# Cross-attention and a mixture of experts on one core: scores, attention and norms of two batches listed in another order

## Chip, core and metric

One core of a Trainium2 chip. The metric is the device time of one execution in microseconds (us), lower is better. Five engines work side by side, each taking its own instructions strictly in the order in which they are listed: TensorE (PE: matrix products and transposes), VectorE (DVE), ScalarE (ACT), GpSimd (POOL) and SyncE (SP, which here only issues DMAs). They wait for each other by semaphores.

## What is computed

```python
def layernorm(x): return (x - mean(x)) / sqrt(var(x) + 1e-5)      # over the last axis

def xattn(q, kv):                       # q (2, 256, 128), kv (2, 512, 128)
    scale = q[:, ::64].reshape(2, 512)  # four rows of q, laid end to end
    p = softmax(einsum('bsd,btd->bst', q, kv) * scale[:, None, :])
    return einsum('bst,btv->bsv', p, kv)

def ffn(x):
    n = layer_norm(x, g1, be1)
    x = x + n + (n @ mix_w + mix_b)
    res, n = x, layer_norm(x, g2, be2)
    probs = softmax(n @ router_w)       # 8 experts, the best two kept
    combine = the two largest probs, at their experts, else 0
    h = silu(n @ w1[e] + b1[e])         # (tokens, 512) for each expert
    y = h @ w2[e] + b2[e]               # (tokens, 128)
    return res + sum over e of combine[:, e] * y

x = x + xattn(layernorm(x), ctx)
out = x + ffn(layernorm(x))
```

All is float32: 512 tokens in two batches, 128 features.

## The kernel before

The 512 tokens are four row blocks of 128, numbered 0 to 3; blocks 0 and 1 are the first batch, 2 and 3 the second. The kernel is one straight program, no loop on the chip: for each engine the source lists its work in the order in which it will run, and this order is written out by hand.

**Attention.** The keys are scaled by columns of `scale_cols` (`kvs`), four blocks of 128 for each batch, turned by TensorE (`turn_keys`) and copied from PSUM (`kTs`). The first batch's four scalings are ScalarE's; of the second's, VectorE does two and GpSimd two. The normalised queries are turned too (`turn_query`, `qT`). `scores(i)` is one product of 128 by 512 for row block i. VectorE takes the row maximum (`row_max`), ScalarE the exponential (`softmax`), TensorE turns the probabilities in four pieces (`turn_probs`), ScalarE and VectorE each copy half of them (`half_pT`; for block 3 ScalarE both), and `attend(i)` is the product with the values, eight TensorE instructions. `attended(i)` on VectorE divides and adds x: that is `x1`.

**Norms and mix.** Two layer norms follow each other on `x1`; they are folded into one. VectorE takes statistics (`x1_stats`, `aggregate`, `variances1`), GpSimd raises to the power of -1/2 (`rstd1_of`, two small powers for each batch). TensorE turns `x1` (`turn_x1`) and multiplies by a prepared matrix `mixwc` (`mix`). VectorE makes `zb = x1 * rstd + mix_const` and `x2 = mix * rstd + zb` (`make_zb`, `make_x2`). Then the norm ahead of the experts: `x2_stats`, `variances2`, GpSimd's `rstd2_of`, and the normalised `u2` (`make_u2`; block 1 is ScalarE's, with `shift2`). TensorE turns `u2` (`turn_u2`), and gain and offset are applied while leaving PSUM, once as float32 on ScalarE (`n2T`) and once rounded to the fast matmul format on VectorE (`n2h`, by `n2_high`); `n2l = n2T - n2h` (`n2_low`) is the rest.

**Constants.** `mixw1 = mix_w + I` is made on GpSimd. TensorE's `prepare_mix` centres the scaled matrix (`mixwc`) and multiplies be1 with `mixw1`; GpSimd adds `mix_b` to the latter (`mix_const`).

**Experts.** Each product with the experts' weights is done in three passes, high by high, low by high and high by low, so that rounded operands give a float32 result. The high parts of the weights are casts on VectorE or ScalarE (`first_high`, `second_high`), the low parts subtractions on GpSimd (`first_low`, `second_low`). TensorE begins with five chunks of hidden units for the first batch's columns (`early_hidden(n, 0)`), turns the second batch's `u2` after the third, does the same chunks for the second batch, the router's `logits` between, and goes on with whole chunks of 512 columns. Of the hidden units VectorE and ScalarE make the high and low parts as well. `hidden` and `project` alternate from there to the end.

`keep_warm(n)` stands for n products of zeros, listed on TensorE where it would otherwise be idle: eight behind `mix(3)`, three behind `turn_u2(0)`.

**DMAs.** SyncE issues them in list order: x, the second batch's keys, small constants, `mix_w`, then `w1` and `w2` expert by expert, with `mix_b`, the router's matrix and the last b2 behind the first expert.

## Time and profile before

| | |
|---|---|
| median of 3 runs | 79.62 us (79.46 to 79.86) |
| profiled execution | 79.53 us, span from first to last instruction 77.5 us |
| busy in the span | TensorE 69.9 us (90%), VectorE 55.1 (71%), ScalarE 52.2 (67%), GpSimd 37.0 (48%) |
| instructions | 1204 |
| DMA | 7.40 MB, 0.60 of the engines from 0 to 8 us, 0.81 from 8 to 24.5 us |

Times in the rows are counted from the span's start. Instructions of one engine overlap at their ends: the next can begin shortly before the one ahead is finished. A row with a count holds consecutive instructions of one kind, from the start of the first to the end of the last. What stands in square brackets at the end is idle time just before, and who ended it. The program's names are cut: `x<-bank` on VectorE is `x1` or `x2`, `qn` also holds `u2`, and `bank` is any PSUM bank. The granted TensorE clock is 1.00 throughout.

### The profile page before, as it was taken

What the parts mean: (1) busy time and instruction counts of PE and PEld (TensorE: products, weight loads), DVE (VectorE), ACT (ScalarE), POOL (GpSimd) and SP (SyncE); (2) the same over time, 40 slices, a digit from 0 to 9 for tenths busy, and PEclk for the clock granted to TensorE, in tenths of its full rate; (3) what the DMA queues carried; (4) which work ended last, traced back from release to release, by engine and by line L of the source; (5) the groups of instructions that cost most, each with busy time, mean ns of one, the idle gap of its engine ahead of it and who ended that gap; (6) DMA issues with size and microseconds to landing.
All of it is one profiled execution on the core that took longest, in us unless ns stands there. A gap on an engine that the chain in (4) does not pass through costs nothing.

```text
span 77.5 us, 1204 instructions
## 1 busy us (share of the span) xinstructions
PE 69.9 (90%) x355; PEld 53.1 (68%) x355; DVE 55.1 (71%) x160; ACT 52.2 (67%) x109; POOL 37.0 (48%) x44
## 2 busy tenths in 40 slices
PE   3998899997779969999949999999999999999960
PEld 1334547995525959878638878888888788789950
DVE  2489589679999455999999549779866566903570
ACT  3365579783677718999999878878788787640000
POOL 5338466644363899202896910003966606390000
DMA  0858789999910000000000799400000000000004
GB/s 8 263 154 226 140 236 365 333 333 333 280 31 4 0 0 0 0 0 0 0 0 8 152 345 282 177 0 0 0 0 0 0 0 0 4 8 0 0 12 123
DMA packets 9234, 7.40 MB, mean 95 GB/s; under 512 B 696, under 2 KB 7308, under 8 KB 9228
## 3 DMA queue, kind: packets, MB, share of 16 engines
q1 hardware_dynamic: 8700, 7.06, 31.0%
q10 hardware_dynamic: 528, 0.26, 1.1%
q8 instruction: 3, 0.05, 0.2%
q14 instruction: 3, 0.02, 0.1%
HBM read 7.04 MB, written 0.28 MB: 94 GB/s over the span
## 4 chain that ended last, share of the span: by engine, by line
PE 62%; DVE 23%; DMA 4%; POOL 3%; issue 3%; ACT 1%; SPq 1%; DVEq 0%; POOLq 0%
PE bank L935 15%; PE bank L931 14%; PE bank L932 14%; DVE hidl L735 6%; PE bank L803 5%; PE bank L995 5%; PE bank L841 4%; DMA xs<-in_x_dram 4%; PE bank L864 3%; POOL rstd L269 2%; DVE w1h L484 2%; DVE hidh L729 2%; DVE zb L597 1%; POOL kvs L274 1%; DVE n2l L628 1%
## 5 line engine op out<-in xcount | busy, mean ns | idle before, releaser
L735 DVE TENSOR_TENSOR hidl<-bank,hidh 128x512 fp32r<-128x512 f32 x28 | 19.0, 685 | 6.9 <-ACT hidh L454 6.7
L447 ACT ACTIVATE bank<-bank,const_cols 128x512 f32<-128x512 f32 x28 | 18.9, 677 | 5.5 <-PE bank L935 5.5
L454 ACT CAST hidh<-bank 128x512 fp32r<-128x512 f32 x26 | 15.9, 611 | 0.0
L931 PE MATMUL bank<-n2h,w1h 128*128 128x512 f32 (+1 forms) x37 | 13.9, 376 | 1.1 <-DVE hidl L735 1.0
L935 PE MATMUL bank<-n2l,w1h 128*128 128x512 f32 (+1 forms) x37 | 13.7, 370 | 0.7 <-DVE n2l L628 0.7
L335 POOL TENSOR_TENSOR pT<-pT 128x512 f32<-128x512 f32 x5 | 6.5, 1306 | 14.7 <-DVE pT L746 14.6
L932 PE MATMUL bank<-n2h,w1l 128*128 128x512 f32 (+1 forms) x37 | 13.4, 361 | 0.0
L282 POOL TENSOR_TENSOR w1l<-w1s,w1h 128x512 fp32r<-128x512 f32 x8 | 10.7, 1340 | 4.0 <-DVE w1h L484 2.1
L932 PE MATMUL bank<-hidh,w2l 128*128 128x512 f32 x28 | 11.1, 395 | 0.0
L935 PE MATMUL bank<-hidl,w2h 128*128 128x512 f32 x28 | 11.1, 395 | 0.0
L931 PE MATMUL bank<-hidh,w2h 128*128 128x512 f32 x28 | 11.0, 394 | 0.0
L286 POOL TENSOR_TENSOR w2l<-w2s,w2h 128x512 fp32r<-128x512 f32 x7 | 9.0, 1286 | 0.8 <-DVE w2h L488 0.8
L931 PEld LDWEIGHTS bank<-n2h,w1h 128*128 128x128 f32 x37 | 7.0, 188 | 3.2 <-DVE hidl L735 1.4
L935 PEld LDWEIGHTS bank<-n2l,w1h 128*128 128x128 f32 x37 | 6.9, 188 | 2.3 <-DVE n2l L628 1.1
L799 PE MATMUL bank<-zeros 128*128 128x512 bf16 x21 | 7.0, 479 | 1.2 <-DVE zeros L490 1.2
L932 PEld LDWEIGHTS bank<-n2h,w1l 128*128 128x128 f32 x37 | 7.0, 188 | 1.1
L746 DVE SCALAR_TENSOR_TENSOR pT<-bank,const_cols,weight_all 128x512 f32<-128x512 f32 x7 | 5.1, 743 | 3.1 <-PE bank L935 3.1
L932 PEld LDWEIGHTS bank<-hidh,w2l 128*128 128x128 f32 x28 | 5.3, 188 | 1.3
L935 PEld LDWEIGHTS bank<-hidl,w2h 128*128 128x128 f32 x28 | 5.3, 188 | 1.3
L931 PEld LDWEIGHTS bank<-hidh,w2h 128*128 128x128 f32 x28 | 5.3, 188 | 1.2
L799 PEld LDWEIGHTS bank<-zeros 128*128 128x128 bf16 x21 | 2.2, 115 | 3.7 <-issue 1.7
L864 PE MATMUL bank<-kv,pT 128*128 128x128 f32 x32 | 4.2, 275 | 0.0
(122 smaller groups left out, 110.3 us busy)
## 6 DMA issues: line engine op xcount, KB each, us to landing
w1s<-in_L_ffn_w_dram SPq DMA_DIRECT2D x8, 256.0 KB, 6.2
w2s<-in_L_ffn_w_dram SPq DMA_DIRECT2D x8, 256.0 KB, 6.1
weight_all<-weight_rows SPq DMA_DIRECT2D x7, 256.0 KB, 5.3
kv<-in_ctx_dram ACTq DMA_DIRECT2D x1, 256.0 KB, 2.9
xs<-in_x_dram SPq DMA_DIRECT2D x2, 128.0 KB, 3.2
kv<-in_ctx_dram SPq DMA_DIRECT2D x1, 256.0 KB, 3.7
out_dram<-result SPq DMA_DIRECT2D x2, 128.0 KB, 1.8
mixw<-in_L_ffn_mix_w_dram SPq DMA_DIRECT2D x1, 64.0 KB, 1.7
```

Source lines behind the costliest of these rows:

```text
L282: nc.gpsimd.tensor_tensor(w1l[:, e], w1s[:, e], w1h[:, e].bitcast(F32), ALU.subtract).then_inc(w1l_ready, 1)
L286: nc.gpsimd.tensor_tensor(w2l[:, e], w2s[:, e], w2h[:, e].bitcast(F32), ALU.subtract).then_inc(w2l_ready, 1)
L335: nc.gpsimd.tensor_tensor(acc, acc if e > 1 else y_part[:, 0], y_part[:, e % 2], ALU.add).then_inc(acc_ready, 1)
L447: nc.scalar.activation(activated(n), chunk_ps(n)[:], ACT.Silu, bias=const_cols[:, n:n + 1]).then_inc(hid_ready, 1)
L454: nc.scalar.copy(hidh[:, n % H_BUFS], activated(n)).then_inc(hidh_ready, 1)
L735: nc.vector.tensor_tensor(hidl[:, n % H_BUFS], activated(n), hidh[:, n % H_BUFS].bitcast(F32), ALU.subtract).then_inc(hidl_ready, 1)
L746: nc.vector.scalar_tensor_tensor(out=y_part[:, e % 2], in0=y_ps[e % Y_BANKS][:], scalar=const_cols[:, bias:bias + 1], in1=weight_all[:, e] ...
L799: nc.tensor.matmul(warm_ps[:], zeros[:, 0:P], zeros[:], start=True, stop=True)
L864: last = nc.tensor.matmul(attn_ps[i][:, 0:D], pT[:, i, j * P:(j + 1) * P], kv[:, i // TB, j], start=(j == 0), stop=(j == KC - 1))
L931: nc.tensor.matmul(ps, high, moving_high, start=start, stop=False)
L932: nc.tensor.matmul(ps, low, moving_high, start=False, stop=False)
L935: return nc.tensor.matmul(ps, high, moving_low, start=False, stop=stop)
```

## The change

Four things are edited together.

- **Order of TensorE's list.** `scores(0)` moves ahead of the last two key transposes of the second batch, `turn_query(1)` ahead of the constants. `turn_probs(0)` comes before `scores(2)`, and `scores(3)` behind `attend(1)`. `prepare_mix` moves up behind `scores(2)`. `turn_probs(3)` moves behind the first two mix products.
- **Order of VectorE's and ScalarE's lists.** On VectorE the copy of the second batch's keys comes behind row maximum 0, row maximum 3 behind the variances of the first batch, and norms of the first batch are listed ahead of the attention results of the second; `n2_high(0)` and `n2_low(0)` come ahead of the second batch's last statistics. On ScalarE the preparation of the mix comes earlier.
- **Work given to another engine.** Two key scalings go from GpSimd to ScalarE, `u2` of block 1 from ScalarE to VectorE (with one `shift` less). `mix_b` is added by TensorE: a third product in `prepare_mix`, identity by `mixb`, accumulated in PSUM, in place of GpSimd's addition; ScalarE copies the sum out.
- **GpSimd and DMAs.** `second_low(0)` moves behind all four `u2`, `first_low(1)` between `rstd1_of(0)` and `rstd2_of(0)`, and `rstd2_of(0)` ahead of `rstd1_of(1)`. `mix_b` and the first two experts' `w1` are issued earlier.

Declarations of tensors and semaphores are left out here, and so are five ScalarE helpers whose text only changes its place.

```diff
...
@@ -232,13 +230,22 @@
             for i, v in enumerate((g1, be1, g2, be2)):
                 sp.dma_start(const_rows[NCH + i:NCH + i + 1, :], v.rearrange("(o d) -> o d", o=1)).then_inc(rows_in, 16)
             sp.dma_start(mixw[:], mix_w).then_inc(mixw_in, 16)
-            for e in range(E):
+            def first_weights(e):
                 sp.dma_start(w1s[:, e], w1_view[:, e]).then_inc(w1_in[e], 16)
+
+            def second_weights(e):
                 sp.dma_start(w2s[:, e], w2_view[:, e]).then_inc(w2_in[e], 16)
-                if e == 0:
-                    sp.dma_start(mixb[:], mix_b.partition_broadcast(P)).then_inc(mixb_in, 16)
-                    sp.dma_start(routw[:], router_w).then_inc(routw_in, 16)
-                    sp.dma_start(b2_last[:], b2[E - 1].partition_broadcast(P)).then_inc(b2_last_in, 16)
+
+            sp.dma_start(mixb[:], mix_b.partition_broadcast(P)).then_inc(mixb_in, 16)
+            first_weights(0)
+            first_weights(1)
+            second_weights(0)
+            sp.dma_start(routw[:], router_w).then_inc(routw_in, 16)
+            sp.dma_start(b2_last[:], b2[E - 1].partition_broadcast(P)).then_inc(b2_last_in, 16)
+            second_weights(1)
+            for e in range(2, E):
+                first_weights(e)
+                second_weights(e)
 
             sp.wait_ge(weightT_ready, 1)
             sp.dma_start(weight_rows.rearrange("e (t p) -> t e p", p=P), weightT[:]).then_inc(weights_out, 16)
@@ -268,12 +275,6 @@
                 pool.wait_ge(var0_ready, b + 1)
                 nc.gpsimd.tensor_tensor(rstd0[:, pair(b)], var_eps[:, pair(b)], minus_half[:, 0:TB], ALU.pow).then_inc(rstd0_ready, 1)
 
-            pool.wait_ge(scale_ready, 1)
-            pool.wait_ge(kv_in[1], 16)
-            for j in range(KC // 2, KC):
-                nc.gpsimd.tensor_scalar(kvs[:, 1, j], kv[:, 1, j], scale_cols[:, KC + j:KC + j + 1], None,
-                                        ALU.mult).then_inc(kvs_pool, 1)
-
             pool.wait_ge(mixw_in, 16)
             nc.gpsimd.tensor_tensor(mixw1[:], mixw[:], ident[:], ALU.add).then_inc(mixw1_ready, 1)
 
...
@@ -291,12 +292,6 @@
                 nc.gpsimd.tensor_tensor(resid[:, i], x1s[:, i], x2[:, i], ALU.add).then_inc(resid_ready, 1)
 
             first_low(0)
-            second_low(0)
-            first_low(1)
-
-            pool.wait_ge(mixb_in, 16)
-            pool.wait_ge(be1_mixed_ready, 1)
-            nc.gpsimd.tensor_tensor(mix_const[:], be1_mixed[:], mixb[:], ALU.add).then_inc(mix_const_ready, 1)
 
             def rstd1_of(b):
                 c = norm1[b]
@@ -311,10 +306,12 @@
 
 
             rstd1_of(0)
+            first_low(1)
+            rstd2_of(0)
             rstd1_of(1)
-            rstd2_of(0)
             rstd2_of(1)
-            pool.wait_ge(u2_dve, T - 1)
+            pool.wait_ge(u2_dve, T)
+            second_low(0)
             first_low(2)
             second_low(1)
             first_low(3)
@@ -359,54 +356,55 @@
 
             query_turned(0)
             query_turned(1)
+            act.wait_ge(kv_in[1], 16)
+            for j in range(KC // 2, KC):
+                nc.scalar.activation(kvs[:, 1, j], kv[:, 1, j], ACT.Copy, scale=scale_cols[:, KC + j:KC + j + 1]).then_inc(kvs_act, 1)
             act.wait_ge(const_tp, 1)
             nc.scalar.copy(const_cols[:], prep_ps[:, 0:ROWS]).then_inc(const_ready, 1)
+            query_turned(2)
+            query_turned(3)
+
...
+            softmax(0)
             act.wait_ge(const_ready, 1)
             act.wait_ge(mixw1_ready, 1)
             nc.scalar.activation(mixwg[:], mixw1[:], ACT.Copy, scale=const_cols[:, G1]).then_inc(mixwg_ready, 1)
             nc.scalar.activation(be1_wide[:], ident[:], ACT.Identity, bias=const_cols[:, BE1], scale=0.0).then_inc(be1_ready, 1)
-
-            query_turned(2)
-            query_turned(3)
-
...
-            softmax(0)
             softmax(1)
             half_pT(0)
+            act.wait_ge(prep_mm, 1)
+            nc.scalar.copy(mix_const[:], prep_ps[:, D:2 * D]).then_inc(mix_const_ready, 1)
+            nc.scalar.copy(mixwc[:], prep_ps[:, 0:D]).then_inc(mixwc_ready, 1)
+            half_pT(1)
             softmax(2)
-            half_pT(1)
-            act.wait_ge(w1h_ready, 1)
             first_high(1)
+            x1_turned(0)
+            half_pT(2)
             softmax(3)
-            half_pT(2)
-            x1_turned(0)
-            act.wait_ge(prep_mm, 1)
-            nc.scalar.copy(be1_mixed[:], prep_ps[:, D:2 * D]).then_inc(be1_mixed_ready, 1)
-            nc.scalar.copy(mixwc[:], prep_ps[:, 0:D]).then_inc(mixwc_ready, 1)
             x1_turned(1)
             half_pT(3)
             act.wait_ge(w2h_ready, 1)
@@ -416,9 +414,6 @@
             first_high(2)
 
             nc.scalar.activation(warm[:], warm[:], ACT.Silu)
-
-            act.wait_ge(shift2_ready, 1)
-            nc.scalar.activation(u2[:, 1], x2[:, 1], ACT.Identity, bias=shift2[:, 1:2], scale=rstd2[:, 1:2]).then_inc(u2_act, 1)
 
             def turned_n2(b):
                 act.wait_ge(u2_tp, b + 1)
@@ -526,10 +521,6 @@
                     for j in range(KC // 2):
                         nc.vector.tensor_scalar(kvs[:, 1, j], kv[:, 1, j], scale_cols[:, KC + j:KC + j + 1], None,
                                                 ALU.mult).then_inc(kvs_dve, 1)
-            dve.wait_ge(kTs_tp, B)
-            nc.vector.tensor_copy(kTs[:, 1], kT_ps[1][:]).then_inc(kTs_dve, 1)
-            first_high(0)
-
             def row_max(i):
                 dve.wait_ge(score_ready, i + 1)
                 nc.vector.reduce_max(negmax[:, i:i + 1], score_ps[i][:], AX_X, negate=True).then_inc(negmax_ready, 1)
@@ -640,52 +631,54 @@
 
 
             row_max(0)
+            dve.wait_ge(kTs_tp, B)
+            nc.vector.tensor_copy(kTs[:, 1], kT_ps[1][:]).then_inc(kTs_dve, 1)
             row_max(1)
-            second_high(0)
-            row_max(2)
             half_pT(0)
             recip_sum(0)
-            row_max(3)
+            first_high(0)
+            row_max(2)
             half_pT(1)
             recip_sum(1)
             attended(0)
             x1_stats(0)
-            half_pT(2)
-            recip_sum(2)
             attended(1)
             x1_stats(1)
             aggregate(0)
             variances1(0)
-            recip_sum(3)
-            attended(2)
-            x1_stats(2)
+            row_max(3)
+            half_pT(2)
+            recip_sum(2)
             make_zb(0)
             make_zb(1)
             make_x2(0)
             make_x2(1)
+            attended(2)
+            x1_stats(2)
+            x2_stats(0)
+            x2_stats(1)
+            aggregate(0, second)
+            variances2(0)
+            shift1_of(0)
+            recip_sum(3)
+            second_high(0)
             attended(3)
             x1_stats(3)
             aggregate(1)
             variances1(1)
-            shift1_of(0)
-            x2_stats(0)
-            x2_stats(1)
-            aggregate(0, second)
-            variances2(0)
+            make_u2(0)
+            make_u2(1)
             make_zb(2)
             make_zb(3)
             make_x2(2)
             make_x2(3)
-            dve.wait_ge(rstd2_ready, 1)
-            shift(shift2, rstd2[:, pair(0)], 0, shift2_ready, second)
-            make_u2(0)
+            n2_high(0)
+            n2_low(0)
             shift1_of(1)
             x2_stats(2)
             x2_stats(3)
             aggregate(1, second)
             variances2(1)
-            n2_high(0)
-            n2_low(0)
             make_u2(2)
             make_u2(3)
             n2_high(1)
@@ -808,24 +801,25 @@
             pe.wait_ge(qrows_ready, 1)
             nc.tensor.transpose(scale_ps[:, 0:QR], qrows[:], ident[0:QR, 0:QR]).then_inc(scale_tp, 1)
 
-            def turn_keys(b):
-                for j in range(KC):
-                    if b == 0:
-                        pe.wait_ge(kvs_act, j + 1)
-                    elif j < KC // 2:
-                        pe.wait_ge(kvs_dve, j + 1)
-                    else:
-                        pe.wait_ge(kvs_pool, j - KC // 2 + 1)
-                    last = turn(kT_ps[b], j, kvs[:, b, j])
-                last.then_inc(kTs_tp, 1)
+            def turn_key(b, j):
+                if b == 0:
+                    pe.wait_ge(kvs_act, j + 1)
+                elif j < KC // 2:
+                    pe.wait_ge(kvs_dve, j + 1)
+                else:
+                    pe.wait_ge(kvs_act, KC + j - KC // 2 + 1)
+                return turn(kT_ps[b], j, kvs[:, b, j])
 
             def turn_query(i):
                 pe.wait_ge(qn_ready, i + 1)
                 turn(qT_ps[i], 0, qn[:, i]).then_inc(qT_tp, 1)
 
             keep_warm(WARM_KEYS)
-            turn_keys(0)
+            for j in range(KC):
+                last = turn_key(0, j)
+            last.then_inc(kTs_tp, 1)
             turn_query(0)
+            turn_query(1)
 
             def turn_constants():
                 pe.wait_ge(rows_in, 96)
@@ -847,7 +841,9 @@
                 pe.wait_ge(be1_ready, 1)
                 pe.wait_ge(center_ready, 1)
                 nc.tensor.matmul(prep_ps[:, 0:D], centering[:], mixwg[:], start=True, stop=True)
-                nc.tensor.matmul(prep_ps[:, D:2 * D], be1_wide[:], mixw1[:], start=True, stop=True).then_inc(prep_mm, 1)
+                pe.wait_ge(mixb_in, 16)
+                nc.tensor.matmul(prep_ps[:, D:2 * D], be1_wide[:], mixw1[:], start=True, stop=False)
+                nc.tensor.matmul(prep_ps[:, D:2 * D], ident[:], mixb[:], start=False, stop=True).then_inc(prep_mm, 1)
 
             def turn_probs(i):
                 pe.wait_ge(prob_ready, i + 1)
@@ -873,31 +869,34 @@
                 pe.wait_ge(x1T_ready, i + 1)
                 if i == 0:
                     pe.wait_ge(mixwc_ready, 1)
-                    pe.wait_ge(be1_mixed_ready, 1)
+                    pe.wait_ge(mix_const_ready, 1)
                 nc.tensor.matmul(mix_ps[i // TB][:, (i % TB) * D:(i % TB + 1) * D], x1T[:, i], mixwc[:], start=True,
                                  stop=True).then_inc(mix_ready, 1)
 
             turn_constants()
-            turn_keys(1)
-            turn_query(1)
+            for j in range(KC // 2):
+                turn_key(1, j)
             scores(0)
+            for j in range(KC // 2, KC):
+                last = turn_key(1, j)
+            last.then_inc(kTs_tp, 1)
             turn_query(2)
             turn_query(3)
             scores(1)
+            turn_probs(0)
             scores(2)
-            turn_probs(0)
-            scores(3)
+            prepare_mix()
             turn_probs(1)
             attend(0)
+            attend(1)
+            scores(3)
+            turn_x1(0)
             turn_probs(2)
-            attend(1)
-            turn_x1(0)
-            prepare_mix()
-            turn_probs(3)
             turn_x1(1)
             attend(2)
             mix(0)
             mix(1)
+            turn_probs(3)
             attend(3)
             turn_x1(2)
             turn_x1(3)
@@ -909,10 +908,7 @@
             def turn_u2(b):
                 for k in range(TB):
                     i = b * TB + k
-                    if i == 1:
-                        pe.wait_ge(u2_act, 1)
-                    else:
-                        pe.wait_ge(u2_dve, max(i, 1))
+                    pe.wait_ge(u2_dve, i + 1)
                     last = turn(n2T_ps[b], k, u2[:, i])
                     last = turn(n2h_ps[b], k, u2[:, i])
                 last.then_inc(u2_tp, 1)
```

## Rows read from the trace of the kernel before

**Rows 1.** Table of stretches: us, busy (instructions) by engine, granted clock, DMA share, GB/s.
```profile
31.00:41.00 10.00, 8.99 (x40) 6.97 (x39) 9.83 (x32) 10.00 (x23) 4.78 (x7) 1.00 0.00 0
41.00:71.00 30.00, 30.00 (x133) 24.28 (x132) 20.14 (x36) 23.11 (x39) 13.56 (x11) 1.00 0.20 63
```

**Rows 2.** Chain of waits in order of time: start, us, what (26 to 29 us).
```profile
27.22 1.11 DVE n2l L628
```

**Rows 3.** Timeline of TensorE: start, us, line, operation, shapes, count, idle before.
```profile
1.17 3.17 PE L799 MATMUL bank<-zeros 128*128 128x512 bf16 x7 [1.17 <-DVE zeros L490]
...
8.47 1.02 PE L841 MATMUL bank<-kTs,qT 128*128 128x512 f32 x2
...
11.26 0.60 PE L803 MATMUL bank<-ident,probs 128*128 128x128 f32 x4
...
13.00 1.06 PE L864 MATMUL bank<-kv,pT 128*128 128x128 f32 x8
...
17.22 0.61 PE L877 MATMUL bank<-mixwc,x1T 128*128 128x128 f32 x4
...
20.69 1.89 PE L799 MATMUL bank<-zeros 128*128 128x512 bf16 x8
23.09 0.70 PE L803 MATMUL bank<-ident,qn 128*128 128x128 f32 x4 [0.51 <-DVE qn L616]
...
28.37 0.39 PE L935 MATMUL bank<-n2l,w1h 128*128 128x256 f32 x1 [0.72 <-DVE n2l L628]
```

**Rows 4.** Timeline of ScalarE, 4 to 23 us.
```profile
4.78 1.28 ACT L351 ACTIVATE kvs<-kv,scale_cols 128x128 f32<-128x128 f32 x4
...
6.96 0.27 ACT L358 COPY qT<-bank 128x128 f32<-128x128 f32 x1
...
10.25 0.69 ACT L375 ACTIVATE probs<-bank,negmax 128x512 f32<-128x512 f32 x1 [0.18 <-DVE negmax L535]
...
16.68 0.38 ACT L382 COPY pT<-bank 128x256 f32<-128x256 f32 x1
...
22.81 0.49 ACT L421 ACTIVATE qn<-x,shift,rstd 128x128 f32<-128x128 f32 x1 [0.47 <-DVE shift L582]
```

**Rows 5.** Timeline of VectorE, 9 to 39 us (lines between are left out).
```profile
9.53 0.69 DVE L535 TENSOR_REDUCE negmax<-bank 128x1 f32<-128x512 f32 x1
...
11.21 0.42 DVE L488 CAST w2h<-w2s 128x512 fp32r<-128x512 f32 x1
...
12.15 0.41 DVE L539 COPY pT<-bank 128x256 f32<-128x256 f32 x1
...
16.49 0.37 DVE L570 TENSOR_SCALAR var_eps<-meanvar 128x2 f32<-128x2 f32 x1
...
18.60 0.60 DVE L607 SCALAR_TENSOR_TENSOR x<-bank,rstd,zb 128x128 f32<-128x128 f32 x2
19.27 0.35 DVE L551 SCALAR_TENSOR_TENSOR x<-bank,probrec,xs 128x128 f32<-128x128 f32 x1
...
20.49 0.48 DVE L612 BATCH_NORM_STATS2 stats<-x 128x6 f32<-128x128 f32 x2
...
21.37 0.60 DVE L597 SCALAR_TENSOR_TENSOR zb<-x,rstd,mix_const 128x128 f32<-128x128 f32 x2
...
23.02 0.48 DVE L612 BATCH_NORM_STATS2 stats<-x 128x6 f32<-128x128 f32 x2
...
24.50 0.42 DVE L628 TENSOR_TENSOR n2l<-n2T,n2h 128x256 fp32r<-128x256 f32 x1
24.84 0.60 DVE L616 TENSOR_SCALAR qn<-x,meanvar,rstd 128x128 f32<-128x128 f32 x2
...
37.48 1.35 DVE L484 CAST w1h<-w1s 128x512 fp32r<-128x512 f32 x1
```

**Rows 6.** Timeline of GpSimd, 20 to 28 us.
```profile
20.59 1.34 POOL L305 TENSOR_TENSOR rstd<-var_eps,minus_half 128x2 f32<-128x2 f32 x2 [2.19 <-DVE var_eps L572]
...
26.76 1.27 POOL L286 TENSOR_TENSOR w2l<-w2s,w2h 128x512 fp32r<-128x512 f32 x1
```

24 lines of the change are left out of this document (11 added, 13 removed).

## The prediction

> **What bounds the kernel now.** I read the table of stretches first. From 41 us to 71 us TensorE is busy for all 30.00 us, so a late start of that stretch reaches the end undiminished; from 31 to 41 us VectorE (9.83 of 10) and ScalarE (10.00) are full, and TensorE waits for them [rows 1]. Then the chain of waits, for what lets the expert phase begin: it runs through VectorE's `n2l` of the second batch, 27.22 to 28.33 [rows 2], to the TensorE pass that needs it at 28.37. TensorE's timeline shows 0.72 us idle just ahead of that pass [rows 3]. So the date that counts is when the second batch's `n2l` is ready. All before it is a long relay in which each engine takes its work in listed order; I therefore replay the new lists with the old durations, against the execution profiled (79.53 us, of which 77.5 is span; its time is 0.09 under the median of 79.62).
>
> **Durations.** Where a row holds several instructions, the spacing is its length less one instruction, over the rest. One score product is two TensorE instructions, 0.86 from start to next product and 1.02 to its end; four transposes 0.44 and 0.60; an attention product of eight 0.89 and 1.06; two mix products, four instructions, 0.61 together; eight warm-up products 1.89, spacing 0.21 [rows 3]. From the start of a softmax to its first transpose 1.01 (10.25 to 11.26) [rows 3, 4]. On VectorE the next operation starts some 0.08 before the last one's end (24.84 behind 24.50 + 0.42); a row maximum lasts 0.69, so 0.60 to the next, a cast of `w2h` 0.42 and half of `pT` 0.41, so 0.33 each [rows 5]. The two halves of `pT` that ScalarE copies for row block 3, 0.38 each and overlapping, take 0.66 [rows 4].
>
> **First batch, after the change.** The first scores stand behind two key transposes, not four and a query. The first query is in SBUF at 6.96 + 0.27 = 7.23 [rows 4], so the product starts near 7.35 where it started at 8.47 [rows 3]: 1.1 us sooner, ending 8.37. Two key scalings go from GpSimd to ScalarE, about 0.30 each by the four that take 1.28 [rows 4]; they end near 7.97, before TensorE is free for those keys at 8.21, so they cost nothing (each further 0.30 would show once they passed 8.21). Row maximum 0: 8.41 to 9.10; softmax 0 at 9.14; its transposes 10.15. The copy of the second keys (0.6) now follows row maximum 0 on VectorE, so row maximum 1 ends at 10.40. TensorE: scores 2 at 10.59, then `prepare_mix`, three 128x128 products now, 0.22 each by the spacing of the mix products [rows 3] (the added one is new to the trace; between 0.11 and 0.3, I take 0.22), from 11.45 to 12.11; transposes 1 to 12.55; attention 0 to 13.44 (before, its start was 13.00 [rows 3]; now 12.55); attention 1 from 13.44, ended 14.50. `attended(1)` on VectorE starts 14.60. Before, `attended(3)` to the first GpSimd power took 19.27 to 20.59 = 1.32, and two powers 1.34 [rows 5, 6]. So `rstd1` of batch 0 is complete at 14.60 + 1.32 + 1.34 = 17.26. The old copy of that step also lost 0.20 us: the variance took 0.37 at 16.49, and 0.17 is usual [rows 5], while GpSimd added `mix_const`; that sum goes to TensorE and the loss with it. Up to here about 1.1 us is won.
>
> **Where it goes.** `scores(3)` now stands behind attention 1: 14.33, ended 15.35. VectorE takes row maximum 3 only after the variances, 15.75, and only then its half of `pT` 2 (16.35 to 16.76). Attention 2 needs that half, so TensorE idles from 15.85 to about 16.90. Behind it in TensorE's queue stand mix 0 and 1 (17.79 to 18.40). VectorE, waiting for them, makes `x2` 0 and 1 at 18.45, against 18.60 before [rows 5]: of 1.1 us, 0.15 is left.
>
> Then the second batch. Softmax 3 starts 16.48, but its transposes stand behind the mixes: 18.23, ended 18.83. ScalarE copies both halves, attention 3 starts 19.63 and ends 20.69. VectorE, meanwhile: `x2` pair and the step after it 0.67 (18.60 to 19.27 before) gives `attended(2)` at 19.12; two spacings on, near 19.70, the statistics of `x2` 0 and 1 with aggregation and variance, 0.88 (20.49 to 21.37 before) [rows 5]; then shift, reciprocal (0.08 each) and the cast of `w2h` 0 (0.33): 21.07. So `attended(3)` starts at 21.07; it was 19.27 [rows 5]: **1.8 us late**.
>
> **The warm-up block.** TensorE's list still has eight warm-up products behind mix 3 and ahead of the transposes of `u2` 0. They began 1.07 us after `x1` 3 was ready (19.62 to 20.69) [rows 3, 5]: now 21.42 + 1.07 = 22.49, and hold TensorE until 24.20. `u2` 0 and 1, both on VectorE now (0.26 more there, a ScalarE operation of 0.49 less [rows 4]), are ready at 22.82, against 23.30, and wait 1.4 us. Meanwhile VectorE makes `zb` and `x2` 2 and 3, to 24.4, and has then nothing but `n2_high(0)`, which needs those transposes. Before, transposes began 23.09 and `n2l` 0 at 24.50, with 0.10 of waiting inside [rows 3, 5]: 24.20 + 1.31 = 25.51. This block costs 0.5; were it hidden, 0.
>
> **Second batch, end.** `n2l` 0 gives way after 0.34 (24.50 to 24.84 before), shift 0.08: statistics of `x2` 2 at 25.93. From there to `u2` 2 was 1.82 (23.02 to 24.84), through GpSimd's power; the old list hid half of it behind `n2_high(0)`, the new one has nothing to put there. `u2` 2 at 27.75, `u2` 3 ready at 28.35 (it was 25.44). From `u2` 1 ready (23.30) to `n2l` 0 was 1.20 [rows 4, 5]: `n2l` 1 starts 29.55. It takes 0.42 when alone and took 1.11 beside GpSimd's `w2l` [rows 2, 5, 6]. GpSimd starts `second_low(0)`, 1.27 long, when `u2` is ready, 28.43, until 29.70, and `n2l` comes through 0.29 later, 29.99, against 29.97 unhindered. TensorE gets it at 30.04. **Sum: 30.04 - 28.37 = +1.67 us.**
>
> Beyond that every engine hangs on this release as before. GpSimd starts its low parts 3 us later and with one more of 1.27 before it; until about 35.6 it catches up with the residuals, for which it waited anyway. The reordered DMAs bring `mixb` and `w1` 1 sooner, and `w2` 0 and `w1` 0 are cast later than they were, `w2` 0 near 20.7 instead of 11.21 [rows 5]; so no cast waits for them. Hence 79.53 + 1.67 = 81.20, and I say **81.2** for the median too. This case's own range: 80.7 (no warm-up block, +1.15) to 81.8.
>
> **Rivals.** *A second collision, 81.6.* GpSimd now lists `first_low(1)` directly behind `rstd1` of batch 0, from 17.26 to 18.53. `zb` 1 reads two SBUF tensors and starts, by my count, at 17.02, 0.24 before. If it comes after, it waits to 18.53, and with it `x2` 0, 0.45 later, and all behind. For it speaks `n2l` at 1.11 instead of 0.42 [rows 2, 5]; against it, both engines count from the same variances. The Trainium skill (SBUF — State Buffer, "Who interferes with whom") holds that GpSimd and a VectorE instruction with two SBUF inputs exclude each other for the whole instruction, whoever starts first; the trace agrees, with those 1.11 us, and the result would be this 81.6 if `zb` 1 starts second.
>
> *An old collision dissolves, 80.3.* `first_high(4)` takes 1.35 us at 37.48 [rows 5], 0.93 over its 0.42, beside GpSimd's `second_low(3)`. If the new order lets VectorE start first there, 0.93 comes back: +0.74. Against it: both engines' dates there come from the same release.
>
> *TensorE's clock falls, 83.7.* The seven warm-up products at the start took 3.17 us, the eight later ones 1.89 [rows 3]: the 1.2 and the 2.4 GHz level. In my replay TensorE has gaps of 1.0, 1.0 and 1.2 us, and is idle half the time from 26.8 to 29.9. A fall there would double the 2.5 us of products that follow. For it: longer gaps than any of before; against: the gap at 28.37 of 0.72 cost nothing beyond itself, and the granted clock is 1.00 in both stretches of [rows 1]. The Trainium skill (TensorE: Matmul & The Clock Gate, "What's actually happening") says that an idle array is gated to half rate; by it the result would be this 83.7 should the gaps be enough.
>
> *Faster, 78.6.* VectorE's sum of work, not the relay, sets the date: then row maxima 1.1 us earlier and the 0.20 saved, less 0.26 for `u2` 1, bring `n2l` 1 at about 27.3, 1.0 us sooner. For it speaks that VectorE's rows now follow nearly end to end from 18.60 to 25.44 [rows 5]. It decides if `attended(3)` still starts by 19.3; my replay has VectorE asleep for about 4 us, 1.2 of it before `x2` 0.
>
> *No difference, 79.8.* The change does little: the warm-up block finds room (1.15) and the old collision dissolves (0.93).
>
> **How the numbers follow.** Forecast 0.58, second collision 0.11, dissolved collision 0.08, clock 0.05: slower 0.82. No difference 0.08, faster 0.10. 0.5% (0.4 us) is what the measurement can tell. The range 79.7 to 82.3 leaves out the faster case, the clock and a little of the rest.
>
> **What would show it.** First row maximum near 8.4. `rstd1` of batch 0 by 17.3. A TensorE gap before attention 2, ended by VectorE's `pT`. `x2` 0 near 18.45, `attended(3)` near 21. `u2` 0 ready well before TensorE's warm-ups end, near 24.2. `n2l` 1 ending near 30.0, and the stretch of dense TensorE starting 1.7 us later. The prediction fails if attention 3 isn't late, or if TensorE isn't waiting for `n2l` 1 when it comes.

## The result, and the profile after

| | before | changed |
|---|---|---|
| median of 4 runs each | 79.74 us (79.46 to 80.00) | 81.11 us (80.93 to 82.68) |
| profiled execution, span | 79.53, 77.5 us | 81.13, 79.1 us |
| ratio of times, 95% interval | | 1.0166 [1.0115, 1.0216] |

The change makes the kernel 1.7% slower. Ratios and their intervals, here and below, leave out executions more than 1.5% above the fastest of their kernel (82.68 here, 83.99 in e2, two of e4, two of e12), while medians hold all. Run once more in another series (**e5** below) it took 80.94 us, ratio 1.0176 [1.0159, 1.0192]. The forecast was 81.2 us, range 79.7 to 82.3. The work itself hardly differs: a row of the page after gives TensorE's, VectorE's and the other engines' busy time.

```profile
PE 70.4 (89%) x357; PEld 53.7 (68%) x357; DVE 54.7 (69%) x160; ACT 52.1 (66%) x110; POOL 35.6 (45%) x41
```

So the time went into waiting. The same two stretches as in [rows 1], of the kernel after:

```profile
31.00:41.00 10.00, 9.56 (x49) 7.78 (x49) 9.07 (x32) 9.63 (x22) 7.29 (x10) 1.00 0.00 0
41.00:71.00 30.00, 29.42 (x127) 23.97 (x128) 21.71 (x38) 24.86 (x43) 14.79 (x12) 1.00 0.19 63
```

From 31 to 41 us VectorE now has 9.07 us of work where it had 9.83: all of the expert phase lies later. TensorE's dense stretch began at 39.83 before and begins at 41.58 now, 1.75 later, hence 29.42 instead of 30.00 busy. Now TensorE's timeline, to be laid beside [rows 3]:

```profile
7.50 1.13 PE L835 MATMUL bank<-kTs,qT 128*128 128x512 f32 x2
...
14.46 1.02 PE L835 MATMUL bank<-kTs,qT 128*128 128x512 f32 x2
...
17.04 1.13 PE L860 MATMUL bank<-kv,pT 128*128 128x128 f32 x8 [0.90 <-DVE pT L530]
18.01 0.61 PE L873 MATMUL bank<-mixwc,x1T 128*128 128x128 f32 x4
18.45 0.60 PE L796 MATMUL bank<-ident,probs 128*128 128x128 f32 x4
19.79 1.16 PE L860 MATMUL bank<-kv,pT 128*128 128x128 f32 x8 [0.74 <-ACT pT L378]
...
22.60 1.89 PE L792 MATMUL bank<-zeros 128*128 128x512 bf16 x8
24.33 0.60 PE L796 MATMUL bank<-ident,qn 128*128 128x128 f32 x4
...
28.22 0.70 PE L796 MATMUL bank<-ident,qn 128*128 128x128 f32 x4 [1.01 <-DVE qn L607]
...
30.12 0.38 PE L931 MATMUL bank<-n2l,w1h 128*128 128x256 f32 x1
...
41.58 0.50 PE L927 MATMUL bank<-n2h,w1h 128*128 128x512 f32 x1 [1.02 <-DVE hidl L728]
```

The first score product starts at 7.50 instead of 8.47. The pass that needs the second batch's `n2l` starts at 30.12 instead of 28.37: again 1.75 later. In between stand the two idle times that the prediction named, 0.90 ahead of attention 2, ended by VectorE's half of `pT`, and 0.74 ahead of attention 3, whose transposes (18.45) stand behind the mix products (18.01). The same time on VectorE, beside [rows 5]:

```profile
8.66 0.69 DVE L526 TENSOR_REDUCE negmax<-bank 128x1 f32<-128x512 f32 x1 [1.12 <-PE bank L835]
...
15.73 0.17 DVE L561 TENSOR_SCALAR var_eps<-meanvar 128x2 f32<-128x2 f32 x1
...
15.88 0.68 DVE L526 TENSOR_REDUCE negmax<-bank 128x1 f32<-128x512 f32 x1
16.48 0.41 DVE L530 COPY pT<-bank 128x256 f32<-128x256 f32 x1
...
16.88 0.60 DVE L588 SCALAR_TENSOR_TENSOR zb<-x,rstd,mix_const 128x128 f32<-128x128 f32 x2
18.65 0.61 DVE L598 SCALAR_TENSOR_TENSOR x<-bank,rstd,zb 128x128 f32<-128x128 f32 x2 [1.18 <-PE bank L873]
...
21.10 0.34 DVE L542 SCALAR_TENSOR_TENSOR x<-bank,probrec,xs 128x128 f32<-128x128 f32 x1
...
22.23 0.60 DVE L607 TENSOR_SCALAR qn<-x,meanvar,rstd 128x128 f32<-128x128 f32 x2
...
24.97 0.55 DVE L613 TENSOR_SCALAR n2h<-bank,const_cols 128x256 fp32r<-128x256 f32 x1 [0.45 <-PE bank L796]
...
27.82 0.60 DVE L607 TENSOR_SCALAR qn<-x,meanvar,rstd 128x128 f32<-128x128 f32 x2 [0.80 <-POOL rstd L304]
...
29.62 0.45 DVE L619 TENSOR_TENSOR n2l<-n2T,n2h 128x256 fp32r<-128x256 f32 x1
...
39.24 1.35 DVE L479 CAST w1h<-w1s 128x512 fp32r<-128x512 f32 x1
```

`attended(3)` starts at 21.10, it was 19.27. The final `n2l` takes 0.45 where it took 1.11, and comes later all the same. GpSimd beside it:

```profile
17.38 1.27 POOL L283 TENSOR_TENSOR w1l<-w1s,w1h 128x512 fp32r<-128x512 f32 x1
...
27.09 0.69 POOL L304 TENSOR_TENSOR rstd<-var_eps,minus_half 128x2 f32<-128x2 f32 x1 [3.32 <-DVE var_eps L568]
28.50 1.28 POOL L287 TENSOR_TENSOR w2l<-w2s,w2h 128x512 fp32r<-128x512 f32 x1 [0.72 <-DVE qn L607]
```

One reading lesson is in the chain of waits of the kernel after (start, us, what; "issue" is time for which the profile shows no wait):

```profile
22.40 1.37 POOL rstd L300 x2
23.77 3.28 issue
27.09 0.70 POOL rstd L304
```

The chain goes from one GpSimd power straight to the one before it and calls the 3.28 us between them issue. GpSimd's own row says what they were: the power at 27.09 waited for VectorE's variances, which stood behind `n2_high(0)`, which waited for TensorE's warm-up products. Where a chain shows a long "issue" on an engine with little work, the timelines have to be read.

Executions differ at their start. In the profiles of e3, e4, e9 and e10 the first statistics start near 3.0 us instead of 2.1, and the first row maximum comes 0.3 to 0.8 us later for it. In e4 it comes 1.7 later, at 10.36: there the first scores also took 1.72 instead of 1.13. Dates of different profiles are therefore compared below as counted from the start of the first row maximum.

### The profile page after: what moved, and what is told of

Its sections match the earlier page's. It is cut to its first block, busy times and chain, and to the rows that moved or that the text cites. A ratio compares the mean times of both kernels' runs of the same rounds, so it can differ in the third digit from the quotient of the medians.

```text
span 79.1 us, 1203 instructions
## 1 busy us (share of the span) xinstructions
PE 70.4 (89%) x357; PEld 53.7 (68%) x357; DVE 54.7 (69%) x160; ACT 52.1 (66%) x110; POOL 35.6 (45%) x41
## 4 chain that ended last, share of the span: by engine, by line
PE 63%; DVE 20%; issue 8%; POOL 3%; ACT 2%; DVEq 0%; POOLq 0%
PE bank L927 14%; PE bank L931 13%; PE bank L928 13%; PE bank L792 6%; DVE hidl L728 6%; PE bank L991 5%; PE bank L796 4%; PE bank L860 4%; PE bank L835 3%; POOL rstd L300 2%; DVE w1h L479 2%; DVE hidh L722 2%; DVE x L542 1%; DVE stats L547 1%; PE bank L920 1%
## 5 line engine op out<-in xcount | busy, mean ns | idle before, releaser
L860 PEld LDWEIGHTS bank<-kv,pT 128*128 128x128 f32 x32 | 3.8, 191 | 2.1 <-ACT pT L378 2.1
```

The source lines that it names most:

```text
L860: last = nc.tensor.matmul(attn_ps[i][:, 0:D], pT[:, i, j * P:(j + 1) * P], kv[:, i // TB, j], start=(j == 0), stop=(j == KC - 1))
```

## The experiments

Three series, each with its own runs of the kernel before: e1 to e4 (79.55 us, 20 runs), e5 to e8 (79.53, 12 runs), e9 to e12 (79.83, 11 runs).

### e5, the changed kernel once more

> The changed kernel, unaltered, as the neighbour of the three others on one chip: 81.1 us by every theory (80.9 to 81.3), ratio to before 1.017 to 1.021.

Measured: 80.94 us (80.89 to 81.11), ratio 1.0176 [1.0159, 1.0192]. The cost is settled at 1.4 us; a few tenths can be told in this series.

### e1, the mix constant alone

The kernel before, with `mix_b` added by TensorE:

```diff
-            nc.gpsimd.tensor_tensor(mix_const[:], be1_mixed[:], mixb[:], ALU.add).then_inc(mix_const_ready, 1)
...
-                nc.tensor.matmul(prep_ps[:, D:2 * D], be1_wide[:], mixw1[:], start=True, stop=True).then_inc(prep_mm, 1)
+                nc.tensor.matmul(prep_ps[:, D:2 * D], be1_wide[:], mixw1[:], start=True, stop=False)
+                nc.tensor.matmul(prep_ps[:, D:2 * D], ident[:], mixb[:], start=False, stop=True).then_inc(prep_mm, 1)
```

> The kernel before with one part of the change alone: mix_b is added by TensorE in a third product of prepare_mix, and GpSimd's addition is gone. Relay theory (the date that counts is the second batch's n2l, and the loss comes from where block 3's attention is listed): the 0.20 us that the variance lost beside GpSimd's addition comes back, but VectorE then waits for attention 2 anyway, so no difference: 79.5 to 79.8 us. Rival (the added product delays TensorE's transposes of block 3, and this is part of the loss): 0.2 us or more slower, 79.9 or above.

Measured: 79.85 us (12 runs), ratio 1.0015 [0.9986, 1.0045]: not to be told from no difference, though the interval leaves room for 0.36 us. Taking GpSimd's addition out of VectorE's way frees 0.20 us on the variances, but the rows show a cost too, the one that the rival named (e1, then the kernel before):

```profile
9.33 0.69 DVE L532 TENSOR_REDUCE negmax<-bank 128x1 f32<-128x512 f32 x1
...
15.58 0.39 PE L849 MATMUL bank<-mixb,ident 128*128 128x128 f32 x2
...
17.52 0.35 DVE L548 SCALAR_TENSOR_TENSOR x<-bank,probrec,xs 128x128 f32<-128x128 f32 x1 [0.92 <-PE bank L863]
```

```profile
17.49 0.35 DVE L551 SCALAR_TENSOR_TENSOR x<-bank,probrec,xs 128x128 f32<-128x128 f32 x1 [0.49 <-PE bank L864]
```

TensorE has no gap between the added product and attention 2. `attended(2)` therefore comes 8.19 behind the first row maximum instead of 7.96 (17.49 less 9.53), and the second batch's `n2l` ends 19.03 behind it instead of 18.80. So in the old order the product costs some 0.2 us of the relay. That is a small part of 1.4 us at most; the main loss isn't here.

### e6, the front alone

e1, and of the change only the order of scores, keys and queries ahead of the first row maximum, with what belongs to it on ScalarE and VectorE (the two key scalings go from GpSimd to ScalarE):

```diff
-            turn_keys(1)
-            turn_query(1)
+            turn_keys(1, range(KC // 2))
             scores(0)
+            turn_keys(1, range(KC // 2, KC))
...
             row_max(0)
+            dve.wait_ge(kTs_tp, B)
+            nc.vector.tensor_copy(kTs[:, 1], kT_ps[1][:]).then_inc(kTs_dve, 1)
             row_max(1)
```

> The kernel before with the front of the change alone: first scores ahead of the second batch's last key transposes, two key scalings on ScalarE, the copy of the second keys behind row maximum 0, the mix constant on TensorE. All orders of block 3, norms, u2, warm-ups and weights' low parts are those of before. Relay theory: the first row maximum comes 0.9 us earlier, but the transposes of probabilities 0 wait behind scores 2, as before, and start 0.3 to 0.4 sooner; VectorE is nearly full from there and keeps 0.2 to 0.4 of it: 79.1 to 79.4 us. Rival (the front itself is the loss, for instance by the scalings on ScalarE or the copy between the row maxima): 79.8 or more.

Measured: 79.40 us (8 runs), ratio 0.9987 [0.9963, 1.0011]. The row maximum starts at 8.55 instead of 9.53, and of this 1.0 us next to nothing reaches the attention results (rows of VectorE, then of TensorE, in e6):

```profile
8.55 0.69 DVE L525 TENSOR_REDUCE negmax<-bank 128x1 f32<-128x512 f32 x1 [0.75 <-PE bank L836]
...
19.15 0.35 DVE L541 SCALAR_TENSOR_TENSOR x<-bank,probrec,xs 128x128 f32<-128x128 f32 x1
```

```profile
12.65 1.06 PE L861 MATMUL bank<-kv,pT 128*128 128x128 f32 x8
```

`attended(3)` comes at 19.15, it was 19.27 [rows 5]. Attention 0 starts at 12.65, it was 13.00 [rows 3]: 0.35 of the front is left there. The product added by e1, which e6 contains, then takes 0.22 of it, and attention 2 starts at 16.20 instead of 16.32. The front without that product was not run. The two together neither cost nor bring anything that these runs can tell, so the 1.4 us must come from the rest of the change.

### e3 and e9, which order makes attention 3 late

e3 takes the changed kernel and puts row block 3 ahead again on TensorE and ScalarE, and its row maximum on VectorE. VectorE's norms of the first batch stay ahead of `attended(3)`:

```diff
             turn_probs(1)
+            scores(3)
             attend(0)
...
-            scores(3)
             turn_x1(0)
             turn_probs(2)
             turn_x1(1)
+            turn_probs(3)
             attend(2)
             mix(0)
             mix(1)
-            turn_probs(3)
```

> The changed kernel with block 3 listed early again: scores 3 directly behind transposes 1, row maximum 3 ahead of attended 0, softmax 3 behind softmax 2, transposes 3 ahead of attention 2. All else (first scores ahead, constants, u2, warm-ups, norms first) stays changed. Relay theory: x1 of blocks 0 and 1 comes 0.9 us later than in the changed kernel, but attention 2 no longer waits 0.9 us for VectorE and attended 3 starts near 19.5 instead of 21.1, so most of the loss goes: 79.3 to 80.0 us. Rival (the loss comes from the list of VectorE's norms, that is from n2_high 0 ahead of the last statistics, or from u2 on VectorE): little comes back, 80.8 to 81.1.

Measured: 82.88 us (6 runs), ratio 1.0394 [1.0343, 1.0445]. My forecast of 79.3 to 80.0 was wrong in sign. Rows of TensorE's attention 3, and of VectorE's `attended(3)`, in e3:

```profile
19.04 1.06 PE L860 MATMUL bank<-kv,pT 128*128 128x128 f32 x8
```

```profile
21.68 0.35 DVE L542 SCALAR_TENSOR_TENSOR x<-bank,probrec,xs 128x128 f32<-128x128 f32 x1
```

Attention 3 ends at 20.10, which is 11.11 after the first row maximum; in the changed kernel it is 12.29. That part did what it should. But its result lies ready for 1.6 us: VectorE's list has `x2` 0 and 1 and the first batch's second norm ahead of it. I had taken one of two causes for the only one.

e9 is the reverse: TensorE's lists as changed, VectorE's norms and GpSimd's powers in the order of before:

```diff
             attended(2)
             x1_stats(2)
-            x2_stats(0)
-            x2_stats(1)
-            aggregate(0, second)
-            variances2(0)
-            shift1_of(0)
-            recip_sum(3)
             second_high(0)
+            recip_sum(3)
             attended(3)
...
+            n2_high(0)
+            n2_low(0)
             make_u2(2)
             make_u2(3)
...
             rstd1_of(0)
             first_low(1)
-            rstd2_of(0)
             rstd1_of(1)
+            rstd2_of(0)
```

The statistics taken out above come again behind `variances1(1)`, and `zb` and `x2` of blocks 2 and 3 come ahead of `u2` 0 and 1.

> The changed kernel with TensorE's and ScalarE's lists as changed (scores 3 behind attention 1, transposes 3 behind the mixes), but on VectorE the norms back in the old order: attended 3 as soon as attention 3 is there, the second batch's variances ahead of the first batch's second statistics, zb and x2 of blocks 2 and 3 ahead of u2 0 and 1, and n2_high 0 behind the last statistics; GpSimd's powers in the old order too. Theory of two causes (TensorE's late block 3 and VectorE's list of norms each hold the second batch): attended 3 still starts near 20.9, because attention 3 ends there, but from it to u2 2 it takes 5.8 us instead of 6.7: n2l 1 is ready 0.9 to 1.1 us sooner than in the changed kernel: 80.0 to 80.4 us. If TensorE's late block 3 alone is the cause: 80.9 to 81.1. If VectorE's list alone is: 79.5.

Measured: 81.58 us (6 runs), ratio 1.0224 [1.0172, 1.0276], where I had said 80.0 to 80.4. Rows of VectorE in e9:

```profile
9.01 0.69 DVE L526 TENSOR_REDUCE negmax<-bank 128x1 f32<-128x512 f32 x1 [0.87 <-PE bank L835]
...
21.41 0.35 DVE L542 SCALAR_TENSOR_TENSOR x<-bank,probrec,xs 128x128 f32<-128x128 f32 x1 [0.81 <-PE bank L860]
...
27.14 0.60 DVE L607 TENSOR_SCALAR qn<-x,meanvar,rstd 128x128 f32<-128x128 f32 x2
...
29.52 1.10 DVE L619 TENSOR_TENSOR n2l<-n2T,n2h 128x256 fp32r<-128x256 f32 x1
```

Now VectorE has nothing ahead of `attended(3)` and idles 0.81 for TensorE, whose attention 3 is late. The four cases together, `attended(3)` counted from the first row maximum:

| | VectorE's norms as before | norms of batch 0 first |
|---|---|---|
| TensorE: block 3 early | 10.60 (e6) | 12.69 (e3) |
| TensorE: block 3 late | 12.40 (e9) | 12.44 (changed) |

Either reordering alone delays it by 1.8 to 2.1 us, and both together cost no more. The end of the second batch's `n2l` shows the same from the same start: 19.64 in e6, 21.66 in e3, 21.61 in e9 and 21.41 in the changed kernel. One reserve: e6 is not the changed kernel with both undone. It also keeps the old place of `prepare_mix`, `u2` of block 1 on ScalarE and the old order of low parts and DMAs; no run separates these. In e9 the norm lists brought `u2` 2 at 18.13 behind the first row maximum instead of 19.16, as meant. It was given back: the first batch's `n2h` comes 0.9 later (26.22, or 17.21 after the row maximum, instead of 16.31), its chunks stand on TensorE ahead of the transposes of `u2` 2 and 3 (28.21), and the last `n2l` falls beside GpSimd again, 1.10 us.

In e3 the same count gives 21.66, only 0.25 more than in the changed kernel. The executions timed are 1.8 us above it, the profiled one 0.9. Of that 0.9 those 0.25 and the later first row maximum (8.99 for 8.66, 0.33) are explained: the dense stretch starts at 42.17, 0.59 late. The rest lies behind that start. For it and for the other executions no record shows why, except that four of the six timed ran at a mean granted clock of 0.979. That part stays open.

### e2, a shorter warm-up block

```diff
-WARM_NORMS = 8
+WARM_NORMS = 2
```

> The changed kernel with two warm-up products behind mix 3 in place of eight. Relay theory: TensorE is free at 23.0 instead of 24.3, so n2h of batch 0 starts when VectorE comes to it, near 24.5 instead of 24.97, and everything behind is 0.4 to 0.5 us earlier: 80.6 to 80.7 us. Rival 1 (the warm-ups wait in the shadow of VectorE's zb and x2): no difference, 81.1. Rival 2 (they are needed to hold TensorE's clock): the passes behind them take twice as long, 82 or more.

Measured: 80.39 us (9 runs), ratio 1.0102 [1.0070, 1.0134]. That is some 0.6 better than the changed kernel, as far as series can be compared: 1.0102 against 1.0176. The forecast price of the block was 0.5.

The execution profiled has a mean granted clock of 0.978 and took 80.81; five of the nine had a clock of 1.00 and took 80.28 to 80.66. Stretches of the profile, and a row of TensorE in it:

```profile
22.00:22.20 0.20, 0.20 (x3) 0.20 (x3) 0.20 (x3) 0.20 (x1) 0.01 (x1) 0.77 0.04 13
22.20:22.60 0.40, 0.40 (x4) 0.37 (x3) 0.40 (x2) 0.38 (x2) 0.40 (x1) 0.50 0.00 0
...
25.60:26.00 0.40, 0.40 (x5) 0.40 (x4) 0.40 (x4) 0.40 (x2) 0.00 (x0) 1.00 0.00 0
```

```profile
24.33 1.40 PE L792 MATMUL bank<-zeros 128*128 128x512 bf16 x3
```

From about 22.1 to 25.5 us TensorE runs at the 1.2 GHz level; three zero products take 1.40 us, 0.81 in the changed kernel. It would be easy to blame the shorter block. But the clock falls ahead of it, in mix products 2 and 3, up to where the two kernels have the same lists, and behind gaps that both have (0.74 and 0.44, among others). Means near 0.978 stand in single executions of other kernels too: the changed one (82.68), e1 (79.96 and 80.03, in a kernel that has the full block). The kernel before has them as well, 10 of its 43 executions in the three series. So such a fall meets some executions of kernels with the full block too. In e2's profile it ends before the dense stretch, and that execution shows only a part of the gain (span 78.7 for 78.9 in e5): no profile shows the 0.6 us undisturbed. A shorter block doesn't raise the median. One execution of e2 had 0.938 and took 83.99; whether the block makes those rarer, nine executions can't say.

### e4 and e8, statistics ahead of n2_high(0)

```diff
-            n2_high(0)
-            n2_low(0)
             shift1_of(1)
             x2_stats(2)
             x2_stats(3)
             aggregate(1, second)
             variances2(1)
+            n2_high(0)
+            n2_low(0)
             make_u2(2)
```

> The changed kernel with n2_high 0 and n2_low 0 behind the second batch's last variances, as before, so that they lie in the shadow of GpSimd's power. u2 3 should be ready near 26.95 instead of 28.42. Relay theory with the shared port: n2l 1 would start near 28.7, but GpSimd is then in its second low part until 29.5, and n2l comes through only near 29.85 instead of 30.07: 80.8 to 81.0 us, n2l 1 lasting about 1.1 us instead of 0.45. Rival (VectorE and GpSimd don't exclude each other here): n2l 1 ends near 29.1, 80.1 us.

Measured: 81.30 us (6 runs), ratio 1.0177 [1.0127, 1.0226], as the changed kernel. The execution profiled took 82.54, with the late start told above. The second batch's statistics did come sooner. But `n2l` now falls beside GpSimd's low parts (row of VectorE, then of GpSimd, in e4):

```profile
30.37 1.09 DVE L619 TENSOR_TENSOR n2l<-n2T,n2h 128x256 fp32r<-128x256 f32 x1
```

```profile
29.91 1.28 POOL L283 TENSOR_TENSOR w1l<-w1s,w1h 128x512 fp32r<-128x512 f32 x1
```

It ends 21.10 after the first row maximum instead of 21.41. e8 takes that collision away: GpSimd waits for `n2l` before its low parts.

```diff
-            pool.wait_ge(u2_dve, T)
+            pool.wait_ge(n2l_ready, B)
```

> The changed kernel with n2_high 0 and n2_low 0 behind the second batch's last variances, and GpSimd waiting for n2l of the second batch before its low parts. If the order on VectorE exposes GpSimd's power (0.8 us of idle VectorE ahead of u2 2), and the run with that order alone only failed by the port, then 0.9 to 1.0 us come back: 80.1 to 80.3 us. If the exposed power doesn't matter: 80.9 to 81.1.

Measured: 80.93 us (5 runs), ratio 1.0172 [1.0148, 1.0196]. I had said 80.1 to 80.3. Rows of VectorE in e8:

```profile
28.47 0.42 DVE L619 TENSOR_TENSOR n2l<-n2T,n2h 128x256 fp32r<-128x256 f32 x1
...
34.50 0.77 DVE L693 COPY wanted<-top 128x8 f32<-128x8 f32 x1
...
36.15 0.42 DVE L699 TENSOR_TENSOR gate<-silu_below,above_rec 128x32 f32<-128x32 f32 x1
...
38.19 0.99 DVE L711 TENSOR_TENSOR weight<-picked,gate_rec 128x32 f32<-128x32 f32 x1
```

`n2l` is ready 0.97 sooner than in e5 (28.89 against 29.86). GpSimd's low parts, moved as a block, now lie beside the small routing operations: the copy of 8 values takes 0.77 instead of 0.17, the two products of 32 values 0.42 and 0.99 instead of 0.19. That is 0.60 + 0.23 + 0.80 = 1.63 lost, against 0.94 saved on the `w1h` cast, which takes 0.41 instead of 1.35, and 0.97 won. The sum, 0.28, is what the span shows (78.6 for 78.9). The dates say the same step by step: e8 is 0.97 ahead of e5 at the copy, 0.66 behind at the start of the `w1h` cast, and 0.27 ahead at the start of the dense stretch (41.11 for 41.38). The waits had moved, not gone. For the forecast I had looked only at the operation that I freed.

### e7, e10, e11 and e12, the collision alone, and a version that beats both

e7 is the kernel before with the same wait on GpSimd, nothing else:

```diff
-            pool.wait_ge(u2_dve, T - 1)
+            pool.wait_ge(n2l_ready, B)
```

> The kernel before, but GpSimd begins the weights' low parts behind first_low(1) only when n2l of the second batch is ready, so nothing of it runs beside that subtraction. Theory of the shared port: n2l of the second batch takes 0.42 to 0.45 us instead of 1.11 and ends near 27.65; everything behind comes 0.65 us earlier: 78.8 to 79.0 us. Rival 1 (it is long for another reason): no difference. Rival 2 (GpSimd's later low parts hold up TensorE or collide later): 79.6 or more.

Measured: 78.76 us (78.70 to 78.94, 5 runs), ratio 0.9902 [0.9888, 0.9917]. In e7 the operation of [rows 2] is the row

```profile
27.20 0.42 DVE L628 TENSOR_TENSOR n2l<-n2T,n2h 128x256 fp32r<-128x256 f32 x1
```

0.42 instead of 1.11, and 0.69 us less there is 0.77 us less at the end. This fits, from the other side, that the date of the second batch's `n2l` reaches the end one for one.

What then still collides is the `w1h` cast, 0.97 at 37.18. e10 and e11 keep e7's wait. e10 lists GpSimd's `second_low(3)` ahead of residuals 2 and 3. e11 lists it ahead of all four, and 2 and 3 behind `first_low(4)`:

```diff
-            for i in range(T):
-                residual(i)
-            second_low(3)
+            second_low(3)
+            residual(0)
+            residual(1)
...
                     first_low(e + ACT_HIGH)
+                    if e == 0:
+                        residual(2)
+                        residual(3)
```

> The kernel before with GpSimd waiting for n2l of the second batch (as in the run that did this alone, 78.8), and with second_low(3) ahead of the residuals of blocks 2 and 3. Theory of the shared port: the cast of w1h 4 takes 0.42 instead of 0.97 to 1.35, but gate and weight (two SBUF inputs) still meet GpSimd and lose 0.2 to 0.3 each: 78.4 to 78.6 us. Rival (the casts are in the shadow of ScalarE, which is full there): 78.8.

> The kernel before with GpSimd waiting for n2l of the second batch, second_low(3) directly behind second_low(2), then residuals 0 and 1, and residuals 2 and 3 only behind first_low(4). Theory of the shared port: GpSimd is idle when VectorE makes the routing weights and casts w1h 4, so 0.2 + 0.2 + 0.5 us of the run that only waited for n2l come back, less a possible 0.1 at the gate: 77.9 to 78.1 us. Rival (ScalarE, full from 31 to 41 us, becomes the bound): 78.4 or more.

Measured: e10 78.55 us, ratio 0.9838 [0.9789, 0.9887]; e11 78.42 us, ratio 0.9820 [0.9781, 0.9858]. e10 is as forecast. For e11 I had said 77.9 to 78.1, and 78.4 or more if ScalarE were the bound; but its series' kernel before took 79.83 instead of 79.53, so the times alone don't decide between the two. In e11:

```profile
37.04 0.42 DVE L487 CAST w1h<-w1s 128x512 fp32r<-128x512 f32 x1
```

The cast is at its own length, as it is in e10. What e11 changes besides is small: the copy of 8 values takes 0.17 for 0.38, `gate` is long in both (0.42 and 0.39). The intervals of the two overlap, so the second step over the first isn't shown. e12 adds e6's front to e11.

> The version with the front of the change and the constant on TensorE (alone worth 0.1 us), and GpSimd's list as in the run before this one. If the gains add: 77.8 to 78.0 us, 0.1 under its neighbour. If the front's gain is lost behind the release that now comes earlier: the same as its neighbour.

Measured: 78.45 us (6 runs), ratio 0.9798 [0.9752, 0.9845], not to be told from e11: the front, with e1's added product, is worth nothing that can be told here either. e11 and e12 are 1.8 to 2.0% faster than the kernel before and some 3.5% faster than the changed one, by ratios of different series (0.9820 over 1.0176 is 0.965).

## Why the prediction was right, and where its steps were off

- **The date that counts.** It was said that the delay of `n2l` reaches the end undiminished. Pass 1.75 later, dense stretch 1.75 later, span 1.6 longer. e7 shows it in the other direction.
- **The front.** First row maximum said 8.41, measured 8.66; in e5 it was 8.47. The first scores began 0.15 late (7.50 for 7.35) and lasted 1.13 for 1.02. Scores 2 said 10.59, measured 10.71; powers of batch 0 complete said 17.26, measured 17.42. The third product of `prepare_mix` took the 0.22 assumed (12.02 to 12.24 in TensorE's timeline), and the variances 0.17 for 0.37.
- **Where it goes.** Attention 2 said 16.90, measured 17.04, with the gap before it ended by VectorE's `pT`. `x2` 0 said 18.45, measured 18.65. So nothing of the front's gain is left there (before: 18.60). e6, in the old order, agrees that the front with the added product brings nothing that can be told (79.40 for 79.53).
- **Attention 3.** `attended(3)` said 21.07, measured 21.10: 1.83 late. This date was right partly by chance: the 0.20 by which `x2` 0 was late was mostly made up behind it, since the pair of `x2` and the step to `attended(2)` take 0.53 (18.65 to 19.18), not the 0.67 that I took over from before. The mechanism was told as one path, through both TensorE's order and VectorE's. The runs showed two, each of which suffices by itself (table above, with its reserve). For the sum this made no difference; for anyone who wants to repair the kernel it does, and my forecast for e3 failed by it.
- **The warm-up block.** `u2` 0 said ready, transposes said 24.20, measured 24.33, 0.45 of waiting on VectorE. Price said 0.5; e2 brings some 0.6.
- **End of the second batch.** `u2` 2 said 27.75, measured 27.82, with 0.80 idle for GpSimd's power. `n2l` said 29.55 to 29.99, measured 29.62 to 30.07. TensorE said 30.04, measured 30.12. Counted from the first row maximum the relay took 21.46 where I had 21.63: the sum came out at 1.75 for 1.67, as 0.25 more in the front less 0.17 behind it.
- **The rivals.** No second collision: `zb` started at 16.88 and `first_low(1)` at 17.38, behind its start. The Trainium skill (SBUF — State Buffer, "Who interferes with whom") has the one that starts second blocked for the whole instruction; the traces agree for `n2l` beside GpSimd's subtractions, 1.09 in e4 and 1.10 in e9. They do not agree for the powers: the first `zb` ran from 16.88 inside GpSimd's second power (16.71 to 17.42), and the two `zb` took their usual 0.60. The old collision stayed, 1.35 at 39.24. The clock was 1.00 throughout in the profiled execution, with TensorE's gaps of 0.90, 0.74 and 1.01; one of the four timed ran at a mean of 0.977 and took 82.68, so the rival that gave 83.7 met one execution in part. VectorE's sum of work didn't set the date: it idled 1.18 before `x2` 0. Parts of the change that no run tests alone are off the path in the trace: `u2` 0 and 1 are ready at 22.83 and taken at 24.33, GpSimd idles 2.16 ahead of `rstd2_of(0)`, and from 8 us on no engine waits for a DMA until the dense stretch starts.
- **What I hadn't weighed.** That the collision in [rows 2] could be removed with one wait was worth more, at 0.8 us down, than any of the moves that the change makes.

## What to carry to other kernels

Where engines take their work in listed order, an earlier start is worth only what survives to the next meeting of two lists: replay the lists with the durations of the trace up to the date that counts, and read at each meeting who comes last. A thing that is late for two reasons is not cured by removing one, and a block of one engine's work that is moved out of the way of one operation lies beside others: list what it will then cover, the smallest ones too. Work that one engine can do at any time belongs where the other has nothing that it would hold up.

## What the runs showed of the hardware that I had not expected

- Small VectorE operations can lose as much as large ones beside GpSimd's additions and subtractions of 128x128 and 128x512: 128x8 copied 0.17 to 0.77, 128x32 by 128x32 0.19 to 0.99 (e8), variances 128x2 0.17 to 0.37 beside a short GpSimd addition (before). A one-input cast from SBUF loses too, 0.42 to 1.35. What is lost is what is left of GpSimd's instruction: the copy and the product end 0.04 behind it (35.27 for 35.23, 39.18 for 39.14), the long `n2l` and the cast 0.27 to 0.30 behind it.
- GpSimd's `rstd` powers, 1.37 us for two, did no such harm: two `zb` with two SBUF inputs each took 0.60 within them (16.88 to 17.48, the powers from 16.05 to 17.42).
- TensorE's clock falls in some executions and not in others of one kernel: in e2 from about 22.1 to 25.5 us in the execution profiled (mean 0.978), not at all in five of nine. The same gaps before it cost the changed kernel's profiled execution no clock.
- The clock column doesn't show everything. It stands at 1.00 from 0 to 4 us, where seven zero products take 3.17, and e4's first scores took 1.72 for 1.13 with 1.00 beside them.
- The first rows of x land 0.8 us later in some executions; the first row maximum shifts by 0.3 to 0.8 with them.
